# A routed two-expert layer beside attention on one core: the order of work inside an expert slot

### Which function is being tuned?

```python
x = L0_attn_x                                   # (2, 1024, 256)
xn = layernorm(x)
# attention: 16 query heads, 4 key heads, head size 16
Q, K, V = heads(xn @ W_q), heads(xn @ W_k), heads(xn @ W_v)
weights = softmax(rope(Q) @ rope(tile(K, 4)).T / sqrt(16))
attn = (weights @ tile(V, 4)) @ W_o
# experts: 8 of 256 x 256, the best 2 for each token
top, chosen = top_k(xn @ Wr, 2);  p = softmax(top)
for e in range(8):
    w_e = where(chosen == e, p, 0).sum(-1)
    g = clip(silu(xn @ Wg[e]), -7, 7)
    out = out + ((g * (xn @ Wu[e])) @ Wd[e]) * w_e
return x + attn + out
```

### What was edited?

TensorE turns the rows of the next slot ahead of the gate product of this one, and the down product of the slot before comes ahead of this slot's maximum products. The maximum products wait for each bank by itself. ScalarE copies the turned rows ahead of silu, and takes the gains ahead of the weights. On VectorE clamp and product are one operation (the upper limit alone, since silu never goes under -7), y is copied one slot earlier in the program, ahead of the maxima, and the rotation's lane swap (with VectorE's cosine products) goes to the slot after its sum and difference. On GpSimd the gathers come ahead of the rotation, whose parts lie at other slots. The lines left out add or drop semaphores and split functions.

```diff
-        PART_SLOTS = (1, 3, 5, 7, 9, 11, 14, 17, 20, 23, 26, 29)
+        PART_SLOTS = (1, 3, 5, 7, 9, 11, 13, 15, 20, 24, 28, 32)
...
-            times_sin(1)
-            times_cos(2)
             for t in range(4, SLOTS):
                 pool.wait_ge(xt_ready, t - 3)
                 gather_rows(t)
-                if part_at(t - 4) is not None and part_at(t - 4) + AHEAD < NP:
-                    q = part_at(t - 4) + AHEAD
+                if t == 4:
+                    times_sin(1)
+                if t == 5:
+                    times_cos(2)
+                if part_at(t - 5) is not None and part_at(t - 5) + AHEAD < NP:
+                    q = part_at(t - 5) + AHEAD
                     if q >= 3:
                         times_cos(q)
                     times_sin(q)
...
             def expert(t, i, last=False, beside=()):
-                act.wait_ge(gu_ready, t + 1)
-                act.activation(act_g[i], gu_ps[i][:, 0:F], ACT.Silu).then_inc(silu_ready, 1)
                 if not last:
                     act.wait_ge(xt_ready, t + 2)
                     act.activation(rows_t[1 - i].rearrange("p c n -> p (c n)"), xt_ps[1 - i],
                                    ACT.Copy).then_inc(rows_t_ready, 1)
+                act.wait_ge(gu_ready, t + 1)
+                act.activation(act_g[i], gu_ps[i][:, 0:F], ACT.Silu).then_inc(silu_ready, 1)
+                first_gains(beside)
                 if t + 2 < SLOTS:
                     take_weights(t + 2)
-                first_gains(beside)
 
...
-                    dve.wait_ge(cos_done, q)
+                    by_vector = sum(vector_cos(o) for o in range(q))
+                    if vector_cos(q - 1):
+                        dve.wait_ge(vector_cos_done, by_vector)
+                    else:
+                        dve.wait_ge(cos_done, q - by_vector)
                     dve.wait_ge(sin_done, q)
                     added = nc.vector.tensor_tensor(rope_a[n][0:rows_q, 0:HALF], rope_a[n][0:rows_q, 0:HALF],
                                                     rope_b[n][0:rows_q, :], ALU.add)
...
-            def rope_step(q):
+            def rope_low_part(q):
                 if 2 <= q <= NP + 1:
                     n = (q - 2) % NB
                     dve.wait_ge(hi_ready, q - 1)
...
+
+            def rope_swap(q):
                 if q < NP:
                     (k, m), n, rows_q = PARTS[q], q % NB, part_rows(q)
...
 
                 v, k = n // STEPS, n % STEPS
                 take_a(v, v, k)
-                take_b(v, v, k)
+                take_high(v, v, k)
+                take_low(v, v, k)
...
             def expert(t, i):
                 dve.wait_ge(silu_ready, t + 1)
-                nc.vector.tensor_scalar(act_g[i], act_g[i], CLAMP, -CLAMP, ALU.min, ALU.max).then_inc(clip_done, 1)
-                dve.wait_ge(clip_done, t + 1)
                 if t >= 2:
                     dve.wait_ge(y_ready, t - 1)
-                nc.vector.tensor_tensor(act_h[i], gu_ps[i][:, F:2 * F], act_g[i], ALU.mult).then_inc(act_ready, 1)
+
+                nc.vector.scalar_tensor_tensor(act_h[i], act_g[i], CLAMP, gu_ps[i][:, F:2 * F],
+                                               ALU.min, ALU.mult).then_inc(act_ready, 1)
...
             for t in range(SLOTS):
-                if t >= 2:
-                    take_y(t - 2, (t - 2) % 4, t % 2, 16 * ((t - 2) // 4) if t >= 6 else None)
                 expert(t, t % 2)
+                if t >= 1:
+                    take_y(t - 1, (t - 1) % 4, (t - 1) % 2, 16 * ((t - 1) // 4) if t >= 5 else None)
                 for n in shared_with(t):
                     first_max(n)
                 if t == 0:
                     rope_sum(1)
-                    rope_step(1)
+                    rope_low_part(1)
+                    rope_swap(1)
                 if part_at(t) is not None:
                     rope_sum(part_at(t) + AHEAD)
-                    rope_step(part_at(t) + AHEAD)
-            for t in range(SLOTS - 2, SLOTS):
-                take_y(t, t % 4, t % 2, 16 * (t // 4), last_y_ps if t == SLOTS - 1 else None)
+                    rope_low_part(part_at(t) + AHEAD)
+                if part_at(t - 1) is not None:
+                    rope_swap(part_at(t - 1) + AHEAD)
+            take_y(SLOTS - 1, (SLOTS - 1) % 4, 0, 16 * ((SLOTS - 1) // 4), last_y_ps)
...
-                pe.wait_ge(mx_taken, taken(v, 3 * k))
                 i, j, rows = 4 * k, k // QT, slice(k % QT * P, (k % QT + 1) * P)
-                for n, (half, keys) in enumerate(((slice(0, STACK), slice(QUART, HALF)), (slice(STACK, P), slice(0, QUART)),
+                for m, (half, keys) in enumerate(((slice(0, STACK), slice(QUART, HALF)), (slice(STACK, P), slice(0, QUART)),
                                                   (slice(STACK, P), slice(QUART, HALF)), (slice(0, STACK), slice(0, QUART)))):
-                    mm(max_bank(v, i + n).rearrange("p (c n) -> p c n", c=2), qs[v][half, j, rows], ka[0][half, :, keys],
+                    if n and m == 0:
+                        pe.wait_ge(gain_ready, n)
+                    elif n:
+                        pe.wait_ge(mx_taken, 3 * (n - 1) + m)
+                    mm(max_bank(v, i + m).rearrange("p (c n) -> p c n", c=2), qs[v][half, j, rows], ka[0][half, :, keys],
                        start=True, stop=True).then_inc(mx_scored, 1)
...
 
-                last = t == SLOTS - 1
-                gate_up(t, i)
-                if not last:
+                if t == 0:
+                    gate_up(t, i)
+                if t < SLOTS - 1:
                     load_expert(t + 1, (i + 1) % 4)
+                    pe.wait_ge(rows_t_ready, t + 1)
                     pe.wait_ge(rows_loaded[(i + 1) % 4], loads)
                     to_columns(t + 1, (i + 1) % 4)
+                if t:
+                    gate_up(t, i)
                 if t < 2:
                     queries_keys(2 * B - 1, [t + 1])
+                if t:
+                    down(t - 1, (i - 1) % 4)
                 for n in beside:
                     first_step(n)
-                if t:
-                    down(t - 1, (i - 1) % 4)
```

More of the change, by code:

```diff
@@ L248, in build @@
         cos_done = sem("cos_done")
+        vector_cos_done = sem("vector_cos_done")
         sin_done = sem("sin_done")
@@ L271, in build @@
         silu_ready = sem("silu_ready")
-        clip_done = sem("clip_done")
         act_ready = sem("act_ready")
@@ L925, in rope_step @@
                         nc.vector.tensor_tensor(rope_a[n][0:rows_q, 0:HALF], projected(k, m)[0:rows_q, :],
-                                                cos_s[0:rows_q, k % 2 * HALF:(k % 2 + 1) * HALF], ALU.mult).then_inc(cos_done, 1)
+                                                cos_s[0:rows_q, k % 2 * HALF:(k % 2 + 1) * HALF], ALU.mult).then_inc(vector_cos_done, 1)
             dve.wait_ge(inverse_ready, 1)
@@ L934, in _ @@
             nc.vector.tensor_scalar(slot_ei[:, :], slot_e[:, :], float(E - 1), None, ALU.min).then_inc(experts_known, 1)
-            rope_step(0)
+            rope_swap(0)
             dve.wait_ge(gate_exp, 1)
@@ L947, in take_a, with take_high @@
                 nc.vector.reduce_max(mx[h][:, STEPS + k, 0:1], max_bank(v, i), axis=X_AXIS).then_inc(mx_taken, 1)
-            def take_b(v, h, k):
+            def take_high(v, h, k):
                 i = 4 * k + 2
@@ L952, in take_b, with take_low @@
                 nc.vector.reduce_max(mx[h][:, STEPS + k, 1:2], max_bank(v, i), axis=X_AXIS).then_inc(mx_taken, 1)
-                dve.wait_ge(mx_scored, scored(v, i + 1))
+            def take_low(v, h, k):
+                i = 4 * k + 3
+                dve.wait_ge(mx_scored, scored(v, i))
                 dve.wait_ge(gain_ready, STEPS * v + k + 1)
-                nc.vector.tensor_tensor_reduce(larger, max_bank(v, i + 1), gain[k % 2], scale=1.0, scalar=-FAR,
+                nc.vector.tensor_tensor_reduce(larger, max_bank(v, i), gain[k % 2], scale=1.0, scalar=-FAR,
                                                op0=ALU.add, op1=ALU.max,
                                                accum_out=mx[h][:, k, 0:1]).then_inc(mx_taken, 1)
+            def take_b(v, h, k):
+                take_high(v, h, k)
+                take_low(v, h, k)
             def join_maxima(v, h):
```

### Where does the old version spend its time?

The page is one execution under the profiler, slowest core; times in us unless marked ns, Lnnn a source line. Parts: engine busy times, 40 slices in busy tenths (PEclk is TensorE's granted clock), DMA queues, the critical chain, the costliest instruction groups (busy, mean ns, idle before and its releaser), DMA issues.

```text
span 529.9 us, 11114 instructions
## 1 busy us (share of the span) xinstructions
PE 506.5 (96%) x4016; PEld 281.5 (53%) x4016; DVE 385.5 (73%) x907; ACT 407.8 (77%) x551; POOL 170.2 (32%) x214
## 2 busy tenths in 40 slices
PE   8999888789899989999999999999999999999997
PEld 8835777778778854444434444444444444444433
DVE  4684877779777857887888878878878878874123
ACT  3636655456465569999999999999999999997772
POOL 4005754544322000413354315424264134500000
PEclk9999999999999999999999999999999999999999
DMA  8981443765455213213222213312313203100101
GB/s 292 372 260 40 129 159 122 205 174 164 146 147 152 53 51 81 62 41 95 69 61 83 82 41 95 89 39 69 86 42 87 85 22 88 36 3 26 46 31 60
DMA packets 41429, 52.77 MB, mean 100 GB/s; under 512 B 9792, under 2 KB 27584, under 8 KB 41376
## 3 DMA queue, kind: packets, MB, share of 16 engines
q1 hardware_dynamic: 29152, 34.36, 21.8%
q0 software_dynamic: 3408, 9.31, 6.6%
q10 hardware_dynamic: 8816, 8.40, 4.8%
HBM read 36.18 MB, written 15.60 MB: 98 GB/s over the span
## 4 chain that ended last, share of the span: by engine, by line
PE 80%; DVE 11%; issue 4%; DMA 2%; ACT 2%; ACTq 1%; DVEq 0%
PE bank L1291 25%; PE bank L1281 11%; PE bank L1223 9%; PE bank L1165 8%; PE bank L1182 8%; PE bank L1233 5%; PE bank L1134 3%; PE bank L1328 3%; PE bank L1277 3%; DMA sin_s<-rope_sin 2%; DVE xn_t L955 2%; DVE xn L996 1%; PE bank L1124 1%; DVE xn L1029 1%; DVE rope_low L912 1%
## 5 line engine op out<-in xcount | busy, mean ns | idle before, releaser
L753 ACT ACTIVATE big<-bank 128x1024 f32<-128x1024 f32 x256 | 249.7, 1024 | 12.3 <-PE bank L1281 11.1
L1291 PE MATMUL bank<-big,v_st 128*32 128x128 f32 (+2 forms) x1696 | 154.3, 435 | 2.1 <-DVE xn L1029 2.1
L1281 PE MATMUL bank<-qs,kb 64*128 64x512 f32 x512 | 131.3, 419 | 0.7 <-ACT big L753 0.7
L947 DVE TENSOR_REDUCE mx<-bank 128x1 f32<-128x512 f32 x128 | 87.8, 686 | 38.9 <-PE bank L1167 38.9
L952 DVE TENSOR_REDUCE mx<-bank 128x1 f32<-128x512 f32 x128 | 87.3, 682 | 13.7 <-PE bank L1182 11.8
L955 DVE CUSTOM_DVE_ANT_0 xn_t<-bank,xn_t 128x512 f32<-128x512 f32 x128 | 87.9, 686 | 1.0
L709 ACT ACTIVATE xn_t<-bank 128x512 f32<-128x512 f32 x128 | 76.2, 595 | 11.1 <-PE bank L1167 3.9
L1281 PEld LDWEIGHTS bank<-qs,kb 64*128 64x128 f32 x512 | 62.7, 185 | 29.3 <-ACT big L753 20.9
L1223 PEld LDWEIGHTS bank<-xn,work 128*128 128x128 f32 x624 | 75.0, 192 | 4.1 <-ACT work L686 1.0
L1223 PE MATMUL bank<-xn,work 128*128 128x128 f32 x624 | 76.0, 275 | 0.8 <-ACT xn L728 0.8
L1291 PEld LDWEIGHTS bank<-big,v_st 128*32 128x32 f32 x1696 | 33.7, 108 | 56.4 <-issue 53.7
(11 more groups left out here) (146 smaller groups left out, 587.2 us busy)
## 6 DMA issues: line engine op xcount, KB each, us to landing
qs<-q_hl SPq DMA_DIRECT2D x64, 128.0 KB, 2.8
rows_out<-xn ACTq DMA_DIRECT2D x37, 128.0 KB
ka<-k_hl SPq DMA_DIRECT2D x64, 64.0 KB
kb<-k_hl SPq DMA_DIRECT2D x64, 64.0 KB
xs<-in_L_attn_x SPq DMA_DIRECT2D x4, 512.0 KB, 6.4
big<-in_L_ffn_Wg SPq DMA_DIRECT2D x16, 128.0 KB, 6.4
big<-in_L_ffn_Wu SPq DMA_DIRECT2D x16, 128.0 KB, 6.5
big<-in_L_ffn_Wd SPq DMA_DIRECT2D x16, 128.0 KB, 6.4
```

The costliest lines, as they stand in the source:

```text
L753: act.activation(probs[kt % 2][:, 2 * j:2 * j + 2, :].rearrange("p r q -> p (r q)"), st_ps[j][:, :], ACT.Exp, scale=1.0 / math.sqrt(HD)).t ...
L947: nc.vector.reduce_max(mx[h][:, STEPS + k, 0:1], max_bank(v, i), axis=X_AXIS).then_inc(mx_taken, 1)
L1281: last = mm(out[i], kb[p][half[i], kt // QT, keys], qs[q][half[i], j, :], start=False, stop=True, skip_group_check=kt % QT > 0)
L1291: last = mm(o_ps[32 * r:32 * (r + 1), columns], v_st[p][:, key_block(kt), :], probs[kt % 2][:, r, columns], start=(kt == 0 and columns.sta ...
```

### How fast was the old version?

| | before |
|---|---|
| median of 3 runs | 533.32 us |
| profiled execution, its own time | 531.68 us |
| its span | 529.9 us |
| TensorE busy | 506.5 us (96%) |
| ScalarE busy | 407.8 us (77%) |
| VectorE busy | 385.5 us (73%) |
| GpSimd busy | 170.2 us (32%) |
| granted TensorE clock | 9 tenths or more in all 40 slices |

### Faster or slower?

Run time went down by 2.5%.

The changed kernel takes 519.75 us (median of 10 runs, 517.23 to 522.59); the kernel before takes 533.31 us in the same runs. The ratio is 0.9748, with a 95% interval of 0.9719 to 0.9776: 13.6 us less. The forecast was 521.8 us, with a range of 517 to 528.

What follows compares the result with a forecast made beforehand. The prediction took TensorE as the busiest engine of the expert stage, losing some 8.1 and 4.5 us to waits. Early 9.0 plus late at most 4.5 made 13.5 us, 11 to 12 expected to stay: 521.8 us, range 517 to 528.

Steps and rivals of the forecast that it cites:

- the sum: Expert stage: 9.0 us from early slots plus at most about 4.5 late, 13.5 us, of which 11 to 12 stay.
- the deduction of 1.5 to 2.5 us: Expert stage: of 13.5 us only 11 to 12 stay, for first slots' starting chain, late VectorE work and GpSimd's sine product.
- The early term: First stretch of expert slots: each pair with a rotation falls from 7.02 to 5.74 us, seven pairs giving 9.0 us.
- the chain that starts them: First expert slots: bound by their starting chain, a reason to keep less than 13.5 us; no size of its own.
- The late term: Second stretch of expert slots: gives at most about the 4.5 us that TensorE waits there.
- The two deductions for rotation: Late rotation slots: VectorE work exceeds 3.73 us; shorter early pairs: GpSimd's sine product may come late; no separate sizes.
- The way to slower: ScalarE's weights behind the gain: gate product waits 1 us in each of 16 slots, about 539 us; chance of slower 0.07.

### Why was the prediction right?

**The main cause.** The kernel went from 533.31 to 519.75 us because TensorE's down product no longer waits for VectorE. The copy of the down product's result (y) moved on VectorE from behind the two other jobs there, the score maxima and the rotation of queries and keys, to right behind the slot's own product of gate and up; and TensorE's down product moved ahead of the products that feed the maxima, so that the early copy does not hold up the maxima. With the copy alone put back late, the changed kernel took 529.76 us and not 519.75: 10.0 of the 13.6 us. The copy moved alone, in the kernel before, gave 531.98 us against 533.39; the copy and the down product moved together gave 525.14 us against 532.68. With the rotation whole in one slot and the rest of the change in, the place of the copy alone parted 536.77 from 521.32 us. Such shares do not add up to the whole, since the parts work through each other.

**The wait was named rightly, and the sum was near.** The prediction said that the down product waits for the copy of y behind the whole rotation. In the profile before, TensorE waited for it 12.6 us in 11 waits; after, not once. It forecast 521.8 us, a gain of 11 to 12 us; 519.75 us was measured, a gain of 13.6. That it came so near is in part luck: in the profiles the slots before 17 gave 7.53 us where the sum had 9.0, and the later ones 6.64 where it had at most 4.5, and the deduction of 1.5 to 2.5 us stood between.

**The early term was right in kind.** It said that a pair of slots, one of them with a rotation, would fall from 7.02 to 5.74 us, 9.0 us for seven such pairs. After, gate products start at 68.36, 71.23 and 74.10 us: 5.74 us the pair. From the gate product of slot 3 (58.59 us before, 59.70 after) to that of slot 17 the time fell from 49.51 to 40.83 us, by 8.68. But these are six pairs and not seven, and their long slots took 4.15 to 5.04 us before: the 4.15 us that the sum took for all is the shortest. The first three slots, with the seventh rotation, gave nothing and lost 1.15 us (12.19 to 13.34): there turning the rows, now ahead of the gate product, waits 1.3 us for ScalarE, whose copy of rows stands behind a high part of the rotation and with it behind a sum on VectorE. That sum took 2.02 us beside a cosine product on GpSimd; the median of the 12 sums is 0.68 us. That the first slots are bound by the chain that starts them was forecast, but not this chain.

**The late term was too small.** It took TensorE's 4.5 us without work for the most that the late slots could give; from slot 17's gate product to the first product of attention the change gave 6.64 us. Of that, 4.85 are time without work (5.01 to 0.16 us) and 1.79 are busy time (78.73 to 76.94). The busy time in the profile has modelled ends, and a slot with maxima and no rotation, whose products stood back to back before, fell from 3.73 to 3.68 us as well. This goes with TensorE's order: with TensorE's and ScalarE's order as before and the rest changed, such slots took 3.73 us or more, and late busy time was 78.67 us. Time without work was no upper bound.

**The two deductions for rotation did not come, one of them for a reason that lay in the change.** It feared that late rotation slots hold more VectorE work than the 3.73 us of a slot, and that GpSimd's sine product would come late. After the change TensorE has no such wait in the late slots, and VectorE's waits name no product of GpSimd. The first fear was sound for the old slots of the rotation: with only the copy and the down product moved, four late slots were 0.7 to 1.1 us longer than their like, 3.2 us in all, each within two slots behind a rotation that shares its slot with maxima. The change moves the late rotations to slots 20, 24, 28 and 32, the ones without maxima, and this the prediction overlooked. With the rotation whole in one slot the late stretch took 77.10 us, just as with it spread, but at those slots, so this does not show that too much work in a slot would be harmless. Spreading the rotation is worth 1.6 us in all (521.32 to 519.75 us, within the spread of the runs after); in the profiles the slots before 17 took 57.61 us without it and 54.17 with it.

**The reason was told by half.** It named the rotation as what stands before the copy, and let the order on TensorE stand as a help to the rows. But with TensorE's and ScalarE's order as before the rest of the change took 523.88 us, 4.1 us more, and in the profiles the late stretch lost 5.2 us of its 6.6: with the maximum products ahead of the down product, these, the down product, the copy of y, the three maxima and the next maximum products form a ring of 4.12 us where TensorE needs 3.73. With the copy moved alone, in the kernel before, the same ring stands in the late slots: 5.2 us were lost there, some 1.7 of them by a fall of TensorE's clock in that execution, against 4.6 gained early.

**The way to slower did not open.** ScalarE copies the weights behind the gain now; no product of TensorE waited for weights in any slot after the first.

**What stays open.** Copy and down product moved together leave 525.14 us, 5.4 us above the change. Of the rest, the spread rotation was taken out by itself, and TensorE's and ScalarE's orders only together. The single clamp and product, rows ahead of silu, GpSimd's order and the new slots of the rotation were not run one by one. That rows ahead of silu and the new slots matter is argued, from waits of 3.6 us for turned rows and from the four long slots in the kernel with copy and down product moved, and not shown.

### What carries over to other kernels?

When an engine works through several jobs in order, put the small operation that another engine waits for ahead of the long ones, and let the long ones fill what is left. Splitting the long job then mattered little here (1.6 us), in a kernel whose late long jobs stand in slots that have room for them. Before moving it, follow the loop round through all engines: an operation moved ahead must not wait for something that itself stands behind the long job's partner on the other engine, or one wait is traded for a ring. Judge such a move by stretches with and without the second job: the copy moved alone looked worthless in the total (531.98 against 533.39 us) because what one stretch won, 4.6 us, the next one lost.

### What did the runs show of the hardware?

The clamp, 128 x 256 values from SBUF to SBUF, took 0.29 to 0.36 us by itself or beside a gather, and 0.71 to 1.28 us in the 13 of 39 slots where a product on GpSimd ran beside it. Timeline before, GpSimd's sine product and VectorE's clamp and product:

```profile
77.96 1.62 POOL L567 TENSOR_TENSOR rope_b<-rope_b,sin_s 128x512 f32<-128x512 f32 x1 [2.77 <-DVE rope_b L919]
...
78.69 1.04 DVE L996 TENSOR_SCALAR xn<-xn 128x256 f32<-128x256 f32 x1
...
79.77 0.42 DVE L1000 TENSOR_TENSOR xn<-bank,xn 128x256 f32<-128x256 f32 x1
```

The clamp ends just behind the sine product (79.73 against 79.58 us). Over the 39 slots it took 293 to 1276 ns. The single operation that replaces it and the product reads one input from PSUM and took 417 to 423 ns every time, as its line after shows:

```profile
L1015 DVE SCALAR_TENSOR_TENSOR xn<-xn,bank x39: 417/421/423, 50.7 to 176.0; 128x256 f32<-128x256 f32 x39
```

VectorE's busy time for clamp and product fell from 39.4 us (22.8 and 16.6) to 16.4. The Trainium skill, page "SBUF — State Buffer", section "Who interferes with whom", says that VectorE and GpSimd share a pair of ports that one holds for a whole instruction, that a `tensor_scalar` in a 2-port mode takes it, and that an instruction with at most one SBUF input outside those modes does not. The trace agrees: 0.29 us to 1.28 for the clamp, 0.42 throughout for the operation with its second input in PSUM. That the clamp ran in such a mode is read from this and not seen in the trace. What this is worth in time was not run by itself.

In two of the profiled executions TensorE's granted clock fell once. Windows of the kernel with only the copy moved, then of the changed kernel with the copy late:

```profile
114.00:117.00 3.00, 0.84 (x7) 0.31 (x5) 2.90 (x8) 1.82 (x4) 2.39 (x3) 1.00 0.58 154
117.00:122.00 5.00, 5.00 (x26) 4.69 (x25) 2.23 (x6) 0.88 (x3) 1.56 (x2) 0.66 0.20 61
...
57.00:60.00 3.00, 1.13 (x8) 0.90 (x7) 2.78 (x6) 1.82 (x4) 1.85 (x2) 0.99 0.25 64
60.00:63.00 3.00, 3.00 (x14) 2.72 (x13) 0.89 (x2) 2.00 (x5) 2.26 (x2) 0.50 0.73 198
```

In the first, TensorE was busy for 0.84 of the 3 us ahead, as the maximum products waited 2.16 us for maxima; then the mean granted clock was 0.66 of full speed for 5 us, so part of it at the lower of its two levels (1.2 and not 2.4 GHz). A gate product of 16 took 3.12 us and not 1.95, and the down product ahead of it 1.64 and not 1.13: some 1.7 us of that execution's 88.99 us late are this, not the ring. In the second, the down product had waited 1.87 us for the copy of y; the clock was 0.50 for 3 us, and a gate product took 3.03 us, a down product 1.53 and the turning of rows 0.63 and not 0.38, again some 1.7 us. The wait alone does not explain it: with the rotation whole and the copy late, TensorE waited 2.48 us at the same place, was busy for 0.52 us from 57 to 60 us, and its clock stayed at 1.00. What sets it off stays open.
